# A vision tower on one core: one decay moved inside its octet, expert outputs a chunk later, last norms together, first products on GpSimd

## The edit

Four things change. The decay of step 4 leaves the list of the octet before and stands in its own octet's step 0, behind the copies of the result and the first part of the preparation. The output tiles of a block are made after chunks 2, 4 and 6 of the next block, with their norms one chunk later too. The last two tiles get banks of their own, the last two chunks of all three last tiles come after the first five, and the three statistics stand ahead of the three scalings, with three buffers for the output instead of two. In the first block the product with the sigmoid is made by GpSimd instead of VectorE, all seven ahead of GpSimd's products with the shares.

```diff
+OUT_AFTER = (2, 4, 6)
+LAST_FREED = BLOCKS * CH * 2 - 2
+def out_tile(b, c):
+    return (b - 1) * BLOCK + OUT_AFTER.index(c)
+def out_bank(t):
+    return 6 + t % 2 if t < TILES - 2 else 2 * SLOTS[BLOCKS - 1, CH - 2, 1][0] + t - (TILES - 2)
...
-                if t == TILES - 1:
-                    pe.wait_ge(s_prod, BLOCKS * CH * 2)
+                if t >= TILES - 2:
+                    pe.wait_ge(s_prod, LAST_FREED)
                 elif t >= 2:
                     pe.wait_ge(s_ot, t - 1)
...
-                    if b and c % 2:
-                        residual((b - 1) * BLOCK + c // 2)
-                        experts_out((b - 1) * BLOCK + c // 2, 0, CH)
+                    if b and c in OUT_AFTER:
+                        residual(out_tile(b, c))
+                        experts_out(out_tile(b, c), 0, CH)
             tail = range(TILES - BLOCK, TILES)
             for t in tail:
                 residual(t)
-                experts_out(t, 0, CH - 1)
+                experts_out(t, 0, CH - 2)
             for t in tail:
-                experts_out(t, CH - 1, CH)
+                experts_out(t, CH - 2, CH)
...
-            DECAYS_AT = {0: (), 1: (), 2: (5,), 3: (6, 7), 4: (), 5: (8,), 6: (9, 10), 7: (11, 12)}
+            DECAYS_AT = {0: (4,), 1: (), 2: (5,), 3: (6, 7), 4: (), 5: (8,), 6: (9, 10), 7: (11,)}
...
-            for m in range(BY_PE, 5):
+            for m in range(BY_PE, 4):
                 decay(0, 0, m)
...
+            def first_unshared(c):
+                n = KROWS[c]
+                pool.wait_ge(s_xa, c + 1)
+                pool.wait_ge(s_sig, c + 1)
+                nc.gpsimd.tensor_tensor(g[0:n, 0, c, :], xa[0:n, c % 2, :], sg[0:n, c % 2, :],
+                                        ALU.mult).then_inc(s_g0, 1)
...
+            for c in range(CH):
+                first_unshared(c)
             for b in range(BLOCKS):
                 for c in range(CH):
                     shared_out(b, c)
...
                 odd_clipped:
+                if 2 <= k < CH + 2:
+                    dve.wait_ge(s_g0, k - 1)
                 V.scalar_tensor_tensor(out=xa[0:n, k % 2, :], ...)
...
-                if c:
+                if b and c:
                     unshared(b, c - 1)
-                elif b:
+                elif b >= 2:
                     unshared(b - 1, CH - 1)
-                if b and c in (3, 5):
-                    out_scaled((b - 1) * BLOCK + (c - 3) // 2)
-                if b >= 2 and c == 0:
+                if b and c in (4, 6):
+                    out_scaled((b - 1) * BLOCK + (c - 4) // 2)
+                if b >= 2 and c == 1:
                     out_scaled((b - 2) * BLOCK + 2)
...
-                if b and c in (2, 4, 6):
-                    out_stats((b - 1) * BLOCK + (c - 2) // 2)
+                if b and c in (3, 5):
+                    out_stats((b - 1) * BLOCK + (c - 3) // 2)
+                if b >= 2 and c == 0:
+                    out_stats((b - 2) * BLOCK + 2)
...
             unshared(BLOCKS - 1, CH - 1)
+            out_stats(TILES - BLOCK - 1)
             out_scaled(TILES - BLOCK - 1)
             for t in range(TILES - BLOCK, TILES):
                 out_stats(t)
+            for t in range(TILES - BLOCK, TILES):
                 out_scaled(t)
```

More of the change, by code:

```diff
@@ L130, in vit_tower @@
         idle = sb("idle", [1, 16])
-        oeps = sb("oeps", [128, 2])
+        oeps = sb("oeps", [128, 3])
         minus_half = sb("minus_half", [128, 2])
@@ L227, in vit_tower @@
         o6 = sb("o6", [128, 6])
-        omv = sb("omv", [128, 2, 2])
-        orstd = sb("orstd", [128, 2])
-        ot = sb("ot", [128, 2, D])
+        omv = sb("omv", [128, 3, 2])
+        orstd = sb("orstd", [128, 3])
+        ot = sb("ot", [128, 3, D])
         s_w2b = sem("second_weights_in")
@@ L266, in vit_tower @@
         s_clip, s_sig, s_xl, s_xa = sem("clipped"), sem("sigmoid_ready"), sem("xl_ready"), sem("xa_ready")
-        s_g1, s_g, s_op = sem("unshared_g_ready"), sem("g_ready"), sem("out_product")
+        s_g0, s_g1, s_g, s_op = sem("first_unshared_ready"), sem("unshared_g_ready"), sem("g_ready"), sem("out_product")
         s_turn, s_rowc, s_rowd = sem("combine_turned"), sem("combine_rows_copied"), sem("combine_rows_out")
@@ L271, in vit_tower @@
         s_ostat, s_orstd, s_ot = sem("out_stat"), sem("out_rstd"), sem("out_tile")
-        s_out = [sem("out_stored0"), sem("out_stored1")]
+        s_out = [sem("out_stored0"), sem("out_stored1"), sem("out_stored2")]
         block = ctx.enter_context(nc.Block())
@@ L391, in store @@
                 sp.wait_ge(s_ot, t + 1)
-                sp.dma_start(out_v[:, t:t + 1, :], ot[:, t % 2:t % 2 + 1, :]).then_inc(s_out[t % 2], 16)
+                sp.dma_start(out_v[:, t:t + 1, :], ot[:, t % 3:t % 3 + 1, :]).then_inc(s_out[t % 3], 16)
             sp.wait_ge(s_ones, 3)
@@ L403, in _ @@
                 for j in range(BLOCK):
-                    if j == BLOCK - 1 and b + 1 < BLOCKS:
+                    if j == 1 and b + 1 < BLOCKS:
                         if b == 1:
@@ L412, in _ @@
                     bias_rows(b + 1)
-            for par in range(2):
-                sp.wait_ge(s_out[par], 16 * TILES // 2)
+            for par in range(3):
+                sp.wait_ge(s_out[par], 16 * TILES // 3)
         def images(ap):
@@ L684, in combine_turned @@
                 mm.then_inc(s_turn, 1)
-            def out_bank(t):
-                return 6 + t % 2 if t < TILES - 1 else 0
             def residual(t):
                 b0, cols = out_bank(t), slice(t * 128, (t + 1) * 128)
-                if t == TILES - 1:
-                    pe.wait_ge(s_prod, BLOCKS * CH * 2)
+                if t >= TILES - 2:
+                    pe.wait_ge(s_prod, LAST_FREED)
                 elif t >= 2:
@@ L721, in _ @@
                         combine_turned(first, last)
-                    if b == 1 and c == 1:
+                    if b == 1 and c == 2:
                         pe.wait_ge(s_w2b, 16 * len(W2_PARTS))
-                    if b and c % 2:
-                        residual((b - 1) * BLOCK + c // 2)
-                        experts_out((b - 1) * BLOCK + c // 2, 0, CH)
+                    if b and c in OUT_AFTER:
+                        residual(out_tile(b, c))
+                        experts_out(out_tile(b, c), 0, CH)
             tail = range(TILES - BLOCK, TILES)
@@ L896, in own_sigmoid @@
                 act.wait_ge(s_clip, k + 1)
+                if 2 <= k < CH + 2:
+                    act.wait_ge(s_g0, k - 1)
+                elif k >= 2:
+                    act.wait_ge(s_g1, k - 1 - CH)
                 fn(sg[0:n, k % 2, :], xg[0:n, k % 2, :], ACT.Sigmoid, s_sig, scale=1.702)
@@ L1000, in _ @@
                 root(b)
+            def first_unshared(c):
[4 more added lines that the diff above has]
+                                        ALU.mult).then_inc(s_g0, 1)
             def shared_out(b, c):
                 k, n, par = b * CH + c, KROWS[c], b % 2
-                pool.wait_ge(s_g1, k + 1)
+                if b == 0:
+                    pool.wait_ge(s_g0, c + 1)
+                else:
+                    pool.wait_ge(s_g1, k + 1 - CH)
                 if c == 0:
@@ L1011, in out_rstd @@
                 pool.wait_ge(s_ostat, t * 3 + 3)
-                nc.gpsimd.tensor_tensor(orstd[:, t % 2:t % 2 + 1], oeps[:, t % 2:t % 2 + 1], minus_half[:, 0:1],
+                nc.gpsimd.tensor_tensor(orstd[:, t % 3:t % 3 + 1], oeps[:, t % 3:t % 3 + 1], minus_half[:, 0:1],
                                         ALU.pow).then_inc(s_orstd, 1)
@@ L1022, in _ @@
                     shared_out(b, c)
-                    if b and c % 2:
-                        out_rstd((b - 1) * BLOCK + c // 2)
+                    if b and c in OUT_AFTER:
+                        out_rstd(out_tile(b, c))
             for t in range(TILES - BLOCK, TILES):
@@ L1328, in unshared @@
                 V.tensor_tensor(g[0:n, b % 2, c, :], xa[0:n, k % 2, :], sg[0:n, k % 2, :], ALU.mult).then_inc(s_g1, 1)
-            def out_bank(t):
-                return 6 + t % 2 if t < TILES - 1 else 0
             def out_stats(t):
-                par = t % 2
+                par = t % 3
                 dve.wait_ge(s_op, t + 1)
@@ L1344, in out_scaled @@
             def out_scaled(t):
-                par = t % 2
+                par = t % 3
                 dve.wait_ge(s_orstd, t + 1)
-                if t >= 2:
-                    dve.wait_ge(s_out[par], 16 * (t // 2))
+                if t >= 3:
+                    dve.wait_ge(s_out[par], 16 * (t // 3))
                 V.tensor_scalar(ot[:, par, :], psum[:, out_bank(t), 0:D], omv[:, par, 0:1], orstd[:, par:par + 1],
```

## The program it belongs to

```python
h = patches @ W + b + pos_emb                      # 64 x 36 x 192
bc = h @ W_bc; B, C = bc[..., :16], bc[..., 16:]
delta = softplus(h @ W_dt @ W_dtp + b_dt)
delta = soft_clamp(delta * rsqrt(mean(delta**2) + 1e-6) * rms_scale)
half = 0.5 * delta[..., None] * A                  # A = -exp(A_log), 192 x 16
A_bar = (1 + half) / (1 - half)
Bx = sqrt(delta)[..., None] * B[:, :, None, :] / (1 - half) * (0.5 * (h + h_prev))[..., None]
s = scan(s_t = A_bar_t * s_{t-1} + Bx_t)           # along the tokens of an image
h = layernorm(h + sum(C * s) + D * h)

w, idx = gate(h)                                   # softmax, 2 of 4 groups, 2 of 8 experts
def swiglu(x): xg = min(x[::2], 7); xl = clip(x[1::2], -7, 7); return xg * sigmoid(1.702 * xg) * (xl + 1)
e_out = swiglu((h @ W1 + B1) * (h @ W3 + B3)) @ W2 + B2      # every expert, hidden 96
out = layernorm(h + sum(combine * e_out) + shared_expert(h))
```

## Where the time went without the edit

| Measure | Value |
| --- | --- |
| median of three runs | 574.14 us |
| profiled execution, its own time | 571.39 us |
| span of the profiled execution | 569.6 us |
| mean granted TensorE clock, share of full | 0.934 |
| TensorE busy | 483.5 us (85%) |
| VectorE busy | 468.6 us (82%) |
| ScalarE busy | 292.0 us (51%) |
| GpSimd busy | 221.8 us (39%) |
| VectorE busy of 45 us, 120 to 165 us (octets) | 43.71 us |
| TensorE, VectorE busy of 25 us, 365 to 390 us (first block) | 21.86, 22.80 us |
| TensorE, VectorE busy of 30 us, 450 to 480 us (later blocks) | 30.00, 21.54 us |

### Its profile

The page is one execution under the profiler, slowest core; times in us unless marked ns, Lnnn a source line. Parts: engine busy times, 40 slices in busy tenths (PEclk is TensorE's granted clock), DMA queues, the critical chain, the costliest instruction groups (busy, mean ns, idle before and its releaser), DMA issues.

```text
span 569.6 us, 7882 instructions
## 1 busy us (share of the span) xinstructions
PE 483.5 (85%) x2619; PEld 338.9 (59%) x2619; DVE 468.6 (82%) x762; ACT 292.0 (51%) x558; POOL 221.8 (39%) x188
## 2 busy tenths in 40 slices
PE   8678888778887887988566798988999999999985
PEld 6443443333433333443122365977999999999984
DVE  2759999999999998998999975889867677777672
ACT  1556777576775767656864066532433332333220
POOL 0414444544445444343486854006222222222231
PEclk9897999989999898897757899998999999999997
DMA  8137191751916619058095010025040301303000
GB/s 292 66 90 182 52 261 28 174 160 50 262 27 169 164 45 227 0 140 216 16 216 124 0 45 5 1 55 116 8 95 15 86 14 29 78 8 98 8 9 28
DMA packets 26945, 52.07 MB, mean 91 GB/s; under 512 B 7058, under 2 KB 16785, under 8 KB 26915
## 3 DMA queue, kind: packets, MB, share of 16 engines
q1 hardware_dynamic: 25986, 51.36, 35.5%
q10 hardware_dynamic: 928, 0.33, 0.2%
HBM read 47.93 MB, written 3.67 MB: 91 GB/s over the span
## 4 chain that ended last, share of the span: by engine, by line
PE 40%; DVE 24%; issue 13%; DMA 10%; ACT 6%; SPq 4%; POOL 2%; DVEq 1%; ACTq 0%; POOLq 0%
PE psum L673 21%; PE psum L710 8%; DMA abar<-lnd_rows 7%; DVE ch L1120 6%; DVE v L1088 6%; DVE h L1108 4%; PE psum L435 2%; SPq L320 2%; PE psum L472 2%; SPq L327 2%; DMA lnd_rows<-lnd 2%; DMA res_low<-comb_rows_out 1%; POOL g L1008 1%; DVE dl L1073 1%; ACT zr L737 1%
## 5 line engine op out<-in xcount | busy, mean ns | idle before, releaser
L928 POOL TENSOR_TENSOR vsum<-v 128x888 f32<-128x888 f32 x63 | 108.1, 1715 | 152.7 <-DVE h L1108 142.5
L1108 DVE TENSOR_TENSOR_SCAN h<-abar,vsum 128x888 f32<-128x888 f32 x64 | 137.0, 2140 | 6.2
L737 ACT ACTIVATE abar<-abar,decay_bias 128x288 f32<-128x288 f32 x186 | 85.3, 525 | 52.6 <-DMA abar<-lnd_rows 52.5
L737 ACT ACTIVATE h<-psum,bias_sb 128x384 f32<-128x384 f32 (+1 forms) x84 | 48.8, 581 | 113.5 <-PE psum L673 113.5
L472 PE MATMUL psum<-u,spread 32*128 32x288 f32 x384 | 55.0, 506 | 36.6 <-POOL u L964 20.0
L1305 DVE SCALAR_TENSOR_TENSOR prod<-psum,bias_sb,h 128x384 f32<-128x384 f32 (+1 forms) x84 | 51.5, 613 | 39.3 <-ACT h L737 39.1
L1088 DVE TENSOR_TENSOR v<-psum,b_rows 128x864 f32<-128x864 f32 x64 | 66.3, 1036 | 9.2 <-PE psum L472 9.2
L1120 DVE TENSOR_TENSOR ch<-h,psum 128x864 f32<-128x864 f32 x64 | 66.8, 1043 | 1.5 <-PE psum L489 0.8
L472 PEld LDWEIGHTS psum<-u,spread 32*128 32x128 f32 x384 | 21.8, 203 | 70.3 <-DVE v L1088 35.0
L673 PE MATMUL psum<-h_hi,w_hi 128*128 128x384 f32 (+1 forms) x168 | 59.4, 353 | 1.2 <-DVE prod L1305 1.1
L435 PE MATMUL psum<-patch_sb,w_tok_sb 128*128 128x296 f32 x192 | 59.7, 436 | 0.0
(11 more groups left out here) (201 smaller groups left out, 822.3 us busy)
## 6 DMA issues: line engine op xcount, KB each, us to landing
abar<-lnd_rows SPq DMA_DIRECT2D x62, 444.0 KB, 8.7
patch_sb<-in_patches_dram SPq DMA_DIRECT2D x7, 888.0 KB, 11.3
res_low<-comb_rows_out SPq DMA_DIRECT2D x3, 864.0 KB, 6.0
res_high<-comb_rows_out SPq DMA_DIRECT2D x3, 864.0 KB, 6.0
lnd_rows<-lnd SPq DMA_DIRECT2D x48, 37.0 KB
out_dram<-ot SPq DMA_DIRECT2D x18, 96.0 KB, 1.6
raw_low<-in_w_low_dram SPq DMA_DIRECT2D x2, 576.0 KB, 7.8
raw_tail<-in_w_tail_dram SPq DMA_DIRECT2D x2, 576.0 KB, 9.2
```

Source lines behind the costliest of these rows:

```text
L737: i = nc.scalar.activation(out, in_, f, **kw)
L928: nc.gpsimd.tensor_tensor(vsum[:, m % 2], v[:, m % 2, 0:3 * W], v[:, m % 2, 1:3 * W + 1], ALU.add).then_inc(s_vs, 1)
L1108: V.tensor_tensor_scan(f3(h[:, :, :]), f3(abar[:, m % AB]), vsum[:, m % 2], 0.0, ALU.mult, ALU.add).then_inc(s_h, 1)
```

## On the chip

Change in run time: -0.59%.

The changed kernel took 567.04 us (median of 20 runs, 562.98 to 571.18) beside 572.67 us for the kernel before (20 runs, 568.44 to 579.2); the ratio is 0.9941, with a 95% interval of 0.992 to 0.9963. Two further comparisons on other occasions gave 0.9867 (0.9809 to 0.9924) and 0.9913 (0.9875 to 0.9951). So the changed kernel is faster by 0.6 to 1.3%. The profiled execution was the fastest of the 20: 562.98 us, a span of 561.2 us.

The account below looks back on a forecast made before the run. The prediction took VectorE to set the pace in the octets. It summed 5.5 (octets), 1.5 (second block) and 5 (end) to 12 us, from 574.1 to 562, and predicted 562.5 us, range 555 to 568.

Parts of the forecast that it names:

- The octets: Octet boundaries: moving step 4's decay behind the copies brings them 2.0 us forward and wins 5 to 6 us of 6.7.
- The step that failed: Octet boundaries: VectorE's v waits 6.7 us in five places behind TensorE's 14.1 us wait for ScalarE's copies.
- the five waits: Octet boundaries: the five places where VectorE's v waits, 6.7 us in all.
- The first block: First block: VectorE loses seven products (3 us), but its own product beside GpSimd's took 1.36 us; no gain counted.
- strongest way to the other side: GpSimd's products cost some 11 us in the first block, octets give nothing, the end gives 5 us: 580 us.
- The second block: Second block: TensorE's 2.8 us wait for GpSimd's g goes, but VectorE is nearly full; 1.5 us counted.
- The end: End: the 2.1 us scaled-tile wait goes, slow matmuls perhaps 1 us, norms 1.7 us less; nearly 5 us.
- The three norms: End: with statistics first and scalings behind, 5.5 us becomes an estimated 3.8 us, 1.7 us less.

## Review

### Why the prediction was right in its direction and wrong in its sum

The kernel became faster mainly through its end: from the third block on it takes 138.3 us for 144.5, in every profile, and with the old order of outputs and norms put back the kernel took 573.3 us for 567.1. That is 6.2 us. Moving the decay gave 2.7 us in the octets in two profiles of the changed kernel and 5.4 in a third, the luckiest; with the outputs or the products put back it gave 1.4 and 1.5 us. The products moved to GpSimd take back about 2.4 us: with them on VectorE again the kernel took 564.75 us. The forecast was 12 us; the medians differ by 5.6, and by 5.4 and 4.5 us in two later comparisons. The time, 567.0 us, is near the upper edge of the range (555 to 568), and the change is under half of the forecast.

Times of runs with one part put back can't be added up here: 6.1 us for the outputs and 5.7 for the decay (572.8 us with it back in its old place), less 2.4 for the products, would make 9.4 us, more than the whole change. So the sizes below are from profiles, of which the kernel before has only one.

**The octets, 5 to 6 us forecast: the mechanism right, the size only for a lucky execution.** The copies did come forward, and TensorE's wait for them fell from 14.1 to 2.7 us. The step that failed was that all of the wait of VectorE's v (the product of a step with TensorE's result), 6.7 us, hung on the copies. One of the five waits, 1.22 us at 41 us, belongs to the start and stayed at about 1 us. The others, 5.5 us, went without a successor in the first profile only, where the octets' stretch shrank by 5.45 us. In two other profiles of the same kernel v still waits 4.4 and 4.0 us, and the stretch shrank by 2.7. TensorE's idle time moved from the copies to ScalarE's squares, which wait in turn for VectorE (5.3 us of waiting became 17), and behind one such idle piece of 2.5 us the granted clock is at the lower of its two levels: a pair of matmuls takes 1.35 us for 0.77, and v waits 1.3 and 0.2 us, at two boundaries of each of these two profiles (three where the outputs or the products were put back). Seven useless matmuls in the idle piece brought the clock back to 1.00 and every period but the last to 35.26 us, so the clock is what holds these boundaries. Whether a typical execution gains more than 2.7 us stays open: with the decay in its old place the median was 5.7 us longer, but its profile shows 3.3 us of that in the octets.

The Trainium skill, "TensorE: Matmul & The Clock Gate", section "What's actually happening", says that the clock is granted by how busy the array has been, in two states; the traces agree with both (0.52 over 8 us behind the idle time, 1.00 when it was filled).

**The first block, no gain and no loss forecast: it cost 2.4 us by the medians, 2.9 us in the block itself.** This is the second step that failed: the prediction knew the price of a product beside GpSimd (1.36 us) and had a heavy loss as its strongest way to the other side, but took the two effects as equal. VectorE was spared about 0.46 us seven times, 3.2 us. In six of seven chunks GpSimd's product met a selection step with two SBUF inputs and held it 0.70 to 0.89 us, 4.8 us in all. At full clock in both profiles the first block took 33.47 us for 30.57, 2.9 us more: VectorE was busy 2.0 us longer and idle 0.9 us longer. In profiles that both lost the clock there, the first two blocks took 71.3 us with the products on GpSimd and 69.6 with them on VectorE.

**The second block, 1.5 us forecast: 0.8 us.** TensorE's wait of 2.8 us for GpSimd's product went, with a stretch at the lower clock behind it (0.50 from 396 to 398 us), and three waits for VectorE, 0.96, 0.98 and 1.98 us, came in its place; the block went from 37.05 to 36.25 us. That VectorE is nearly full there was seen, and still priced too low.

**The end, nearly 5 us forecast: 6.2 us.** The wait of 2.1 us for the scaled tile and the half clock behind it went; the first of the last statistics comes 4.2 us earlier, counted from the third block's start, where 3 was forecast. The three norms take 3.3 us for 5.5, where 3.8 was forecast.

With the measured terms the sum is 6.2 + 0.8 + 2.7 - 2.9 = 6.8 us. In the two later profiles the first two blocks lose another 1.6 us at half clock behind a wait of 2.33 us for VectorE's selection of the experts, which leaves 5.2 us, beside the 4.5 to 5.6 us of the medians. With the products back on VectorE the clock fell there too, behind a wait of 2.02 us, so the moved products are not needed for this loss; in the one profile of the kernel before, the same wait of 2.01 us cost no clock. Whether the change causes the loss stays open.

### What to carry to other kernels

When a wait is removed, look for the next wait of the same engine: here the idle time only moved and grew into one piece, TensorE's clock took back half of the gain in two of three profiles, and the first profile alone didn't show it. Work moved from VectorE to GpSimd is not free where both read SBUF: price it by what VectorE runs at that moment, since one held operation here cost 0.8 us against 0.46 us spared. The surest gain lay at the end of the program, where one tile's work waits for another's: its 6.2 us came in every profile.

### What the hardware showed that was not expected

The scatter of one kernel is as wide as the change, and the granted clock goes with it: among 20 runs of the changed kernel the mean clock was 0.934 in the shortest (562.98 us) and 0.913 in the longest (571.18 us). Which of the two sets the other off, these means don't tell. The same program with the same 2.5 us of idle time kept the full clock at all boundaries up to the last in one profile and lost it at two of them in two others. And a higher mean clock is not a shorter time: with the idle time filled the mean was 0.95 for 0.923, and the span 565.3 us for 564.7.
